# Recurrent stage: VectorE's dependent operations set apart by work of the next step

**Profiler page.** The page is one execution under the profiler, slowest core; times in us unless marked ns, Lnnn a source line. Parts: engine busy times, 40 slices in busy tenths (PEclk is TensorE's granted clock), DMA queues, the critical chain, the costliest instruction groups (busy, mean ns, idle before and its releaser), DMA issues.

```text
span 2088.5 us, 32058 instructions; the slowest of 8 cores (2080.2 to 2088.5 us)
## 1 busy us (share of the span) xinstructions
PE 1740.8 (83%) x10168; PEld 856.3 (41%) x10168; DVE 1084.9 (52%) x1576; ACT 937.3 (45%) x1751; POOL 408.2 (20%) x428
## 2 busy tenths in 40 slices
PE   3757778757787767999999997877776999999997
PEld 1323233323444444444444443444444444444443
DVE  6989788844666664222223113566666242333423
ACT  6787887644666652121222212566664222222210
POOL 2211111324332211010101014332320102020302
PEclk9878778766899988999999998999996999999999
DMA  9401212574656474530212077465555912130301
GB/s 192 85 21 36 81 41 76 108 192 91 142 104 134 79 155 92 98 121 1 92 30 79 33 119 132 88 124 119 106 107 117 177 56 91 31 112 7 101 25 61
DMA packets 115576, 190.75 MB, mean 91 GB/s; under 512 B 39890, under 2 KB 60882, under 8 KB 115412
## 3 DMA queue, kind: packets, MB, share of 16 engines
q1 hardware_dynamic: 77332, 129.35, 20.9%
q0 software_dynamic: 38080, 59.35, 19.5%
HBM read 193.48 MB, written 46.15 MB: 115 GB/s over the span
## 4 chain that ended last, share of the span: by engine, by line
PE 62%; DVE 16%; ACT 9%; issue 8%; DMA 2%; DVEq 1%; POOL 0%; ACTq 0%; SPq 0%; POOLq 0%
PE bg_l L734 15%; PE by_l L763 15%; PE ba_l L734 14%; PE psa_l L506 7%; PE psa_l L628 3%; PE psa_l L551 3%; DVE MX_l L1033 2%; ACT PRB_l L1419 2%; DVE SS_l L1019 2%; DMA YT_l<-ya 1%; DVE AA L930 1%; DVE BS L777 1%; ACT PTB_l L1431 1%; PE psa_l L573 1%; DVE PP L861 1%
## 5 line engine op out<-in xcount | busy, mean ns | idle before, releaser
L1167 DVE SCALAR_TENSOR_TENSOR HACT_l<-ba_l,SMW,GE_l 128x512 bf16<-128x512 f32 x168 | 126.2, 751 | 422.4 <-PE ba_l L734 401.4
L734 PE MATMUL bg_l<-HB_l,W1G_l 128*128 128x512 bf16 x1408 | 334.4, 381 | 0.0
L1520 ACT ACTIVATE GE_l<-bg_l,SMW 128x512 bf16<-128x512 f32 (+1 forms) x176 | 120.9, 687 | 449.8 <-PE bg_l L734 416.5
L734 PE MATMUL ba_l<-HB_l,W1G_l 128*128 128x512 bf16 x1344 | 317.5, 379 | 0.0
L763 PE MATMUL by_l<-W2P_l,HACT_l 128*128 128x512 bf16 x1408 | 307.3, 379 | 0.0
L506 PE MATMUL psa_l<-WQKV_l,HQ_l 128*128 128x512 bf16 x768 | 212.9, 430 | 4.8 <-DVE WR L807 3.7
L734 PEld LDWEIGHTS bg_l<-HB_l,W1G_l 128*128 128x128 bf16 x1408 | 137.8, 98 | 168.6 <-issue 4.3
L1033 DVE TENSOR_REDUCE MX_l<-psa_l 128x2 f32<-128x1280 f32 (+4 forms) x128 | 169.2, 1322 | 70.6 <-PE psa_l L556 39.4
L763 PEld LDWEIGHTS by_l<-W2P_l,HACT_l 128*128 128x128 bf16 x1408 | 136.8, 98 | 163.7
L1419 ACT ACTIVATE PRB_l<-psa_l,MX_l 128x640 bf16<-128x640 f32 (+4 forms) x256 | 183.8, 726 | 40.6 <-DVE MX_l L1033 36.4
L1779 POOL TENSOR_TENSOR YS_l<-YS_l,B2B_l 128x1024 f32<-128x1024 f32 x32 | 75.2, 2349 | 631.0 <-DMA YS_l<-yb 631.0
(11 more groups left out here) (155 smaller groups left out, 2390.9 us busy)
## 6 DMA issues: line engine op xcount, KB each, us to landing
W1G_l<-w1i POOLq DMA_DIRECT2D x10, 2048.0 KB, 20.0
YR_l<-ya SPq DMA_DIRECT2D x32, 512.0 KB, 4.3
yb<-YR_l SPq DMA_DIRECT2D x32, 512.0 KB, 2.8
YL_l<-yb SPq DMA_DIRECT2D x64, 256.0 KB, 5.7
YS_l<-yb SPq DMA_DIRECT2D x32, 512.0 KB, 3.5
W2P_l<-w2p POOLq DMA_DIRECT2D x10, 1024.0 KB, 33.7
YT_l<-ya POOLq DMA_DIRECT2D x64, 128.0 KB, 5.1
ya<-YS_l SPq DMA_DIRECT2D x16, 512.0 KB, 3.4
```

What stands on the lines that cost most here:

```text
L734: i = pe.matmul(bank[:], R.W1G[j // 4][:, kc, s_ % 8 * 128: s_ % 8 * 128 + 128], R.HB[:, kc, :], start=(kc == 0), stop=(kc == CH - 1))
L1167: v.scalar_tensor_tensor(R.HACT[pr, j, :], (R.BG if last else R.BA)[jp][pr, :], smw(f"b1i{l}")[pr, 2 * j:2 * j + 1], R.GE[pr, jp, :], ALU. ...
L1520: s.activation(R.GE[po, jp, :], R.BG[jp][pi, :], AF.Gelu, bias=smw(f"b1i{l}")[pi, bc:bc + 1]).then_inc(act_done.sem, act_done.tick("gelu", ...
```

**Timings so far.**

- time, median of 3: 2085.28 us (2084.43 to 2085.99)
- profiled execution: 2090.06 us, span of its slowest core 2088.5 us
- spans of the 8 cores: 2080.2 to 2088.5 us
- busy share of the span: TensorE, VectorE, ScalarE, GpSimd: 83%, 52%, 45%, 20%
- 110 to 250 us (140 us): VectorE, ScalarE, TensorE busy: 116.52, 110.79, 91.83 us
- 250 to 400 us (150 us): VectorE, ScalarE, TensorE busy: 129.48, 115.97, 114.04 us

**Computes.**

```python
h  = layernorm(x)
xk = h*tmk + h_prev*(1-tmk)                  # xv, xr alike
k, v, r = xk @ Wk.T, xv @ Wv.T, sigmoid(xr @ Wr.T)
# for each token t, state (aa, bb, pp), per channel:
ww = u + k_t;  p = max(pp, ww)
e1, e2 = exp(pp - p), exp(ww - p)
wkv_t = (e1*aa + e2*v_t) / (e1*bb + e2 + 1e-9)
ww2 = w + pp;  p2 = max(ww2, k_t)
e1b, e2b = exp(ww2 - p2), exp(k_t - p2)
aa, bb, pp = e1b*aa + e2b*v_t, e1b*bb + e2b, p2
out = (r * wkv) @ Wo.T
x   = x + layernorm(out)
y   = layernorm(x)                           # input of the attention layers
```

**Change tried.** The helpers are split (`stats_v` into `bn1_v`/`ag1_v` and `bn2_v`/`ag2_v`, `decay_v` into `pp_v`, `dd_v`, `d12_v`, `wkv_v` into `nq_v`, `wk_v`; `av`, `sv`, `nm` leave `state_v`), and `rwkv_v` calls them in another order. The operations, their tiles and their shapes stay. The numerator operations of step ps-1 now stand among the scans and clamps of step ps. The wait between the two `bn_stats` of a pair is gone, since they write different halves. GpSimd's copy of the carries of BB and AA waits for `av` instead of `nm`. ScalarE's, TensorE's and SyncE's lists are as before.

```diff
-        def stats_v(v, BS, MV, srcs, *name):
+        def bn1_v(v, t):
+            v.wait_ge(*xsem(t))
+            if t:
+                v.wait_ge(dve_done.sem, dve_done.at("m1", t - 1))
             for h in range(2):
-                if dve_done.n:
-                    v.wait_ge(dve_done.sem, dve_done.n)
-                v.bn_stats(BS[:, 6 * h:6 * h + 6], srcs[h]
-                           ).then_inc(dve_done.sem, dve_done.tick())
-            v.wait_ge(dve_done.sem, dve_done.n)
-            v.bn_aggr(MV, BS[:]).then_inc(dve_done.sem, dve_done.tick(*name))
+                v.bn_stats(BS1[:, 6 * h:6 * h + 6], xsrc(t)[:, 512 * h:512 * h + 512]
+                           ).then_inc(dve_done.sem, dve_done.tick("b1", t))
+
+        def ag1_v(v, t):
+            v.wait_ge(dve_done.sem, dve_done.at("b1", t))
+            v.bn_aggr(MV1[:, t, 0:2], BS1[:]
+                      ).then_inc(dve_done.sem, dve_done.tick("m1", t))
...
             for ps in range(NPS):
-                p = ps % 4
                 g = ps - 6
-                if ps < NPS:
-                    decay_v(v, ps)
-                if 0 <= g < NT:
-                    ln2_v(v, g)
-                if 1 <= ps <= NPS:
-                    wkv_v(v, ps - 1)
+                last = ps % 4 == 3 and ps + 1 < NPS
+                pp_v(v, ps, 0)
+                if ps:
+                    av_v(v, ps - 1)
+                pp_v(v, ps, 1)
+                if ps:
+                    sv_v(v, ps - 1)
+                dd_v(v, ps)
+                if ps:
+                    nm_v(v, ps - 1)
+                d12_v(v, ps)
+                if g >= 0:
+                    bn2_v(v, g)
+                if ps:
+                    nq_v(v, ps - 1)
+                if g >= 0:
+                    ag2_v(v, g)
+                if ps:
+                    wk_v(v, ps - 1)
                 if ps + 6 < NT:
-                    ln1_v(v, ps + 6)
-                last = p == 3 and ps + 1 < NPS
+                    bn1_v(v, ps + 6)
                 if last:
-                    dx_v(v, ps // 4 + 1)
-                if 0 <= g < NT and not last:
-                    z_v(v, g)
-                if ps < NPS:
-                    state_v(v, ps)
+                    dx_v(v, ps // 4 + 1, 0)
+                elif g >= 0:
+                    z_v(v, g, 0)
+                if ps + 6 < NT:
+                    ag1_v(v, ps + 6)
+                if last:
+                    dx_v(v, ps // 4 + 1, 1)
+                elif g >= 0:
+                    z_v(v, g, 1)
+                state_v(v, ps)
                 if last:
                     mix_v(v, 0, ps // 4 + 1)
-                    if 0 <= g < NT:
-                        z_v(v, g)
+                    if g >= 0:
+                        z_v(v, g, 0)
+                        z_v(v, g, 1)
                     mix_v(v, 1, ps // 4 + 1)
                     mix_v(v, 2, ps // 4 + 1)
-            wkv_v(v, NPS - 1)
-            ln2_v(v, 10)
+            av_v(v, NPS - 1)
+            bn2_v(v, 10)
+            sv_v(v, NPS - 1)
+            ag2_v(v, 10)
+            nm_v(v, NPS - 1)
+            nq_v(v, NPS - 1)
+            wk_v(v, NPS - 1)
             for g in range(10, NT):
                 if g + 1 < NT:
-                    ln2_v(v, g + 1)
-                z_v(v, g)
+                    bn2_v(v, g + 1)
+                z_v(v, g, 0)
+                if g + 1 < NT:
+                    ag2_v(v, g + 1)
+                z_v(v, g, 1)
                 x1_v(v, g)
...
             if ps:
-                g.wait_ge(dve_done.sem, dve_done.at("nm", ps - 1))
+                g.wait_ge(dve_done.sem, dve_done.at("av", ps - 1))
             g.tensor_copy(BB[:, :, 1:2], CBB[:, cs].unsqueeze(2)
                           ).then_inc(pool_done.sem, pool_done.tick("bi", ps))
```

More of the change, by code:

```diff
@@ L782, in ln1_v @@
[L782 to L787, removed]
-            v.wait_ge(pe_done.sem, pe_done.at("o", g, 1))
+                v.bn_stats(BS1[:, 6 * h:6 * h + 6], xsrc(t)[:, 512 * h:512 * h + 512]
[4 more added lines that the diff above has]
+                      ).then_inc(dve_done.sem, dve_done.tick("m1", t))
@@ L789, in ln2_v, with bn2_v, ag2_v @@
+        def bn2_v(v, g):
+            v.wait_ge(pe_done.sem, pe_done.at("o", g, 1))
+            if g:
+                v.wait_ge(dve_done.sem, dve_done.at("m2", g - 1))
+            for h in range(2):
+                v.bn_stats(BS2[:, 6 * h:6 * h + 6], po(g)[:, 512 * h:512 * h + 512]
+                           ).then_inc(dve_done.sem, dve_done.tick("b2", g))
+        def ag2_v(v, g):
             if g >= 4:
                 x1_made(v, g - 4)
-            stats_v(v, BS2, MV2[:, g % 4, 0:2], [po(g)[:, 0:512], po(g)[:, 512:1024]],
-                    "m2", g)
@@ L794, in z_v @@
[L794 to L809, removed]
+            v.wait_ge(dve_done.sem, dve_done.at("b2", g))
@@ new lines, in ag2_v, with z_v @@
+            v.bn_aggr(MV2[:, g % 4, 0:2], BS2[:]
+                      ).then_inc(dve_done.sem, dve_done.tick("m2", g))
+        def z_v(v, g, h):
+            if h == 0:
+                if g < 14:
+                    v.wait_ge(xb_in[g % 2], 16 * (g // 2 + 1))
+                v.wait_ge(act_done.sem, act_done.at("r2", g))
+                if g >= 12:
+                    v.wait_ge(pe_done.sem, pe_done.at("r", NPS - 1, 1))
+                elif g >= 2:
+                    v.wait_ge(act_done.sem, act_done.at("y0", g - 2))
+                    y0_landed(v, g - 2)
+                else:
+                    v.wait_ge(act_done.sem, act_done.at("h", 4 + g))
+            hs = slice(512 * h, 512 * h + 512)
+            v.scalar_tensor_tensor(zb(g)[:, hs], po(g)[:, hs], MV2[:, g % 4, 2:3],
+                                   xres(g)[:, hs], ALU.mult, ALU.add
+                                   ).then_inc(dve_done.sem, dve_done.tick("z", g, h))
@@ L819, in x1_v, with dx_v @@
                             ).then_inc(dve_done.sem, dve_done.tick("x1", g))
[L821 to L830, removed]
+        def dx_v(v, b, q):
+            if q == 0:
+                v.wait_ge(act_done.sem, act_done.at("ht", 4 * b + 3))
+                if b:
+                    v.wait_ge(pool_done.sem, pool_done.at("hc", b))
+                    v.wait_ge(act_done.sem, act_done.at("sc", 2, b - 1))
+            cs = slice(4 * q, 4 * q + 4)
+            v.tensor_tensor(DX[:, cs, :], H[:, b % 2, cs, 2:FT + 2],
+                            H[:, b % 2, cs, 1:FT + 1], ALU.subtract
+                            ).then_inc(dve_done.sem, dve_done.tick("dx", b, q))
         def mix_v(v, m, b):
@@ L851, in mix_v, with pp_v, dd_v @@
                                 ).then_inc(dve_done.sem, dve_done.tick("mix", m, b))
-        def decay_v(v, ps):
-            p = ps % 4
[L855 to L864, removed]
+        def pp_v(v, ps, j):
+            oc = 2 * (ps % 4) + j
+            v.wait_ge(pe_done.sem, pe_done.at("k", ps, j))
+            if ps and j == 0:
+                v.wait_ge(pool_done.sem, pool_done.at("po", ps - 1))
+                v.wait_ge(dve_done.sem, dve_done.at("dd", ps - 1))
+            v.tensor_tensor_scan(PP[:, j, 1:FT + 1],
+                                 smw("w")[:, oc:oc + 1].to_broadcast([128, FT]),
+                                 kpair(ps, j), CPP[:, oc:oc + 1], ALU.add, ALU.max
+                                 ).then_inc(dve_done.sem, dve_done.tick("pp", ps, j))
+        def dd_v(v, ps):
             v.wait_ge(pool_done.sem, pool_done.at("pi", ps))
@@ L872, in decay_v, with d12_v @@
                             ALU.subtract).then_inc(dve_done.sem, dve_done.tick("dd", ps))
+        def d12_v(v, ps):
+            p = ps % 4
             v.wait_ge(dve_done.sem, dve_done.at("dd", ps))
@@ L886, in decay_v, with nq_v @@
                                 ).then_inc(dve_done.sem, dve_done.tick("d2", ps, j))
-        def wkv_v(v, ps):
-            b, p, k = ps // 4, ps % 4, ps % 2
+        def nq_v(v, ps):
             v.wait_ge(act_done.sem, act_done.at("rq", ps))
@@ L893, in wkv_v, with wk_v @@
                             ).then_inc(dve_done.sem, dve_done.tick("nq", ps))
-            v.wait_ge(dve_done.sem, dve_done.at("nq", ps))
+        def wk_v(v, ps):
+            b, p, k = ps // 4, ps % 4, ps % 2
             v.wait_ge(act_done.sem, act_done.at("rg", ps, 1))
@@ L897, in wkv_v @@
                 v.wait_ge(pe_done.sem, pe_done.at("o", 4 * (b - 2) + 3, 1))
+            v.wait_ge(dve_done.sem, dve_done.at("nq", ps))
             v.tensor_tensor(WKVR[:, b % 2, 2 * p:2 * p + 2, :], UN[:], RG[:, k], ALU.mult
@@ L905, in state_v @@
                 v.wait_ge(pool_done.sem, pool_done.at("bo", ps - 1))
-                v.wait_ge(dve_done.sem, dve_done.at("nm", ps - 1))
             for j in range(2):
@@ L932, in state_v, with av_v, sv_v, nm_v @@
                                      ).then_inc(dve_done.sem, dve_done.tick("aa", ps, j))
+        def av_v(v, ps):
             v.wait_ge(pool_done.sem, pool_done.at("ai", ps))
```

(14 more changed lines are left out.)

**Forecast.** VectorE's list was taken to bound the recurrent stage: about 8.5 us from seven early steps plus 2 from four late ones, less 3.5 at three boundaries, gives 7 us. Predicted 2078.5 us, range 2073 to 2086.

**Outcome.** New time over old: 0.9933, so faster.

The kernel after takes 2072.36 us against 2085.92 us for the kernel before in the same comparison. The ratio is 0.9933, 95% interval 0.9921 to 0.9945: faster by 0.67%, about 14 us. (A few executions in which one die runs at a lower clock are left out of all ratios.)

A forecast was written before the change was run, and what follows sets the result against it.

The forecast's parts named there:

- VectorE limits the stage: Recurrent stage: VectorE's list bounds it, with gaps only where an operation waits for its predecessor or for ScalarE.
- The change leaves VectorE's busy time alone: VectorE in the recurrent stage: the change closes gaps and leaves busy time as it was.
- The gaps from the AA scan to DD, put at 0.4 us: Ordinary step, AA scan to DD's end: 6.15 us including 0.4 gaps falls to 5.05 us, 1.1 us less.
- the eleven ordinary steps that the prediction counted: Steps 1, 2, 3, 5, 6, 7, 9 and 10, 11, 13, 14, numbered by the DD at which each ends.
- the forecast of 7 us: Sum by the last step: about 8.5 us from early steps plus 2 from late ones, less 3.5 at boundaries.
- 1.0 to 1.5 us for each of seven early steps, together 8.5: Steps 1, 2, 3, 5, 6, 7, 9: saving ahead of DD, nm mostly fitting into VectorE's existing waits behind it.
- 0.5 us for each of four late steps: Steps 10, 11, 13, 14: 0.5 us saved each, together 2, as nothing fills the wait for ScalarE's reciprocal root.
- The forecast that `nm` and `nq` delay ScalarE's root: Late steps: nm and nq, 1.38 us, stand ahead of the aggregate, so ScalarE's reciprocal root starts later.
- A loss of 1.2 us at each of three block boundaries: Block boundaries: av, sv, nm no longer fill waits for ScalarE's scaling; about 1.2 us lost each, 3.5 in all.
- The end of the stage hangs on the weight load that follows v of the last step: Stage end: weight loads start when TensorE has made v of the last step, move with it, and later stages follow.
- The other side (ScalarE limits more steps, +4 us): Eleven ordinary steps: nm and nq ahead of ScalarE's inputs cost 1 us each; +4 us net, 2089.5 us; slower 0.06.

**Why the kernel got faster by twice what was predicted.**

The main cause: VectorE sets the pace of the ordinary steps of the recurrent stage, and every operation that waits for the one just before it cost it 0.18 to 0.34 us: 0.19 where that wait stood last in the code, 0.26 with one further wait behind it, 0.34 with two. The change puts an independent operation into most of these places. In a step that VectorE limits alone the time fell from 18.01 to 16.26 us with the same operations. The rows account for it: 0.82 us from the waits ahead of the three numerator products `av`, `sv`, `nm` and of DD, 0.33 ahead of the clamp, 0.37 ahead of the two halves of the statistics, 0.07 each ahead of `wk` and of the BB scan, and 0.09 from rows that became a little shorter.

Moving the three numerator products alone made the kernel 10.2 us faster, of the 14, and the stage (from its first DD to its last AA scan) 12.0 us shorter, of 15.1. Taking only this move out of the finished kernel lost 9.8 us and 12.0 us. Putting back two waits per pair of statistics, with the order left alone, made such a step 0.40 us longer and the stage 3.5 us. A faster granted clock of TensorE is not the cause: cores at 0.77 and at 0.85 took the same time in these steps within one execution.

Point by point:

- **VectorE limits the stage: right.** The stage got 15.1 us shorter by the order of VectorE's list and its waits, and the later stages followed (1632.1 and 1630.7 us from the first attention product to the end).
- **The change leaves VectorE's busy time alone: wrong as the profile counts it.** It fell from 1084.9 to 1069.6 us, 13.1 us of it by overlap between neighbours, which the prediction put at nothing.
- **The gaps from the AA scan to DD, put at 0.4 us: the step that failed.** The prediction took the idle time between the rows for the whole cost of a wait, and the sum of durations, 2.45 + 1.22 + 1.38 = 5.05 us to the end of DD, for the floor. But neighbours without a wait overlap by 0.08 to 0.09 us, so that the stretch comes out at 4.66 us (73.11 to 77.77). DD starts 7.38 us behind AA before and 5.90 us after: 1.48 us saved and not 1.1, in ten of the eleven ordinary steps that the prediction counted, so that this term explains about 4 of the 8 us between the forecast of 7 us and the 15.1 us of the stage (an estimate). The overlap could be read before: of the kernel before, `nm` at 74.66 lasts 0.69 us and the next scan starts at 75.27, 0.08 us before its end.
- **1.0 to 1.5 us for each of seven early steps, together 8.5: mis-sized.** They gave 12.8 us (1.48, 1.75, 1.75, 1.56, 1.75, 2.35, 2.15). Behind DD the third product costs 0.60 us, and the waits ahead of the clamp and of both halves of the statistics give more than that back: from DD to the BB scan 0.27 us are saved with one pair of statistics, and 0.9 in the two early steps with two pairs. Where the BB scan waits for ScalarE anyway (1.48 and 1.56 us) nearly nothing is saved behind DD.
- **0.5 us for each of four late steps: too low, and one step left out.** These four were to give 2 us and gave 4.1 (1.37, 0, 1.47, 1.29). The forecast that `nm` and `nq` delay ScalarE's root was right in kind, but not in size. The two products take 1.20 us between DD and the aggregate, and the waits removed there give back 0.94 us (0.34 clamp, 0.40 statistics, 0.20 aggregate). These are the rows of the last step, before:

```profile
387.11 1.22 DVE L870 TENSOR_TENSOR DD<-PP,pk 128x1024 f32<-128x1024 f32 x1 [0.17 <-DVE PP L861]
...
391.95 0.21 DVE L780 BATCH_NORM_AGGREGATE MV<-BS 128x2 f32<-128x12 f32 x1
```

and after:

```profile
372.99 1.22 DVE L877 TENSOR_TENSOR DD<-PP,pk 128x1024 f32<-128x1024 f32 x1
...
378.10 0.20 DVE L798 BATCH_NORM_AGGREGATE MV<-BS 128x2 f32<-128x12 f32 x1
378.29 0.69 DVE L910 TENSOR_TENSOR WKVR<-UN,RG 128x1024 bf16<-128x1024 bf16 x1
380.50 1.41 DVE L814 SCALAR_TENSOR_TENSOR Z<-po,MV,XB 128x512 f32<-128x512 f32 x2 [1.52 <-ACT MV L1255]
```

  The aggregate ends 5.05 us behind the start of DD before and 5.31 us after, 0.26 us later. The wait ahead of Z grows from 0.61 to 1.52 us, yet the BB scan starts only 0.19 us later behind DD, against 1.48 us saved ahead of it: 1.29 us a step. The prediction also counted eleven ordinary steps where there are twelve; the one left out gave 1.29 us. Step 10 (from the eleventh DD to the twelfth) gave nothing on five of the eight cores, and 0.7 us or a little more on three: its Z waits 2.18 us, and ScalarE has no pause there. Its rows after:

```profile
258.76 1.22 DVE L877 TENSOR_TENSOR DD<-PP,pk 128x1024 f32<-128x1024 f32 x1 [0.29 <-POOL PP L1615]
...
267.60 1.41 DVE L814 SCALAR_TENSOR_TENSOR Z<-po,MV,XB 128x512 f32<-128x512 f32 x2 [2.18 <-ACT MV L1255]
```

- **A loss of 1.2 us at each of three block boundaries: nearly right in size, in part for another reason.** The reason given was that the numerator products filled time ahead of waits for ScalarE's scaling and now lie behind them. The boundaries lost 0.88, 1.38 and 1.01 us. With the products back ahead of the mixes, 0.9 us returned from AA to DD at the first and at the third boundary, as the reason given would have it; at the second nothing did, since ScalarE sets the time there. What putting them back is worth in the kernel's time stays open: the ratios to the kernel before are 0.9919 with them and 0.9933 without, with overlapping intervals; the stage became 2.0 us shorter.
- **The end of the stage hangs on the weight load that follows v of the last step: the times moved as forecast, the reason is not shown.** The load was issued 14.6 us earlier and the first attention product began 15.5 us earlier. But no run changed the load alone, and the chain of work that ended last does not name it. It goes from the last AA scan to GpSimd's transfer of YT_l, and from that to the load of XB and the last output products. The long piece of that chain, before and after:

```profile
405.25 29.95 DMA YT_l<-ya
...
391.33 32.70 DMA YT_l<-ya
```

  The weight load, issued at 391.0 us and landed 30.5 us later in the kernel before, is under way during this transfer. Whether it is what makes it long stays open.
- **The other side (ScalarE limits more steps, +4 us): did not happen.** It limits the second boundary, step 10 on most cores, and sets the BB scan in the late steps, but there too the saving ahead of DD remained.

The Trainium skill, page "VectorE: DVE Perf Modes", section "The DRAIN you can't avoid", reports eight VectorE copies that took the same time with a semaphore after each as with one at the end. Here every operation signals a semaphore in both kernels, so no run tests the signal. What cost time is the wait for the operation just before, and there the traces decide: two `bn_stats` took 1.49 us with the waits and 1.28 us without. The Trainium skill, page "Perfetto Trace Analysis", section "DVE / Act Engine Instruction (TENSOR_ADD, Activation, etc)", puts the spread of the semaphore's update behind the end of the reported window. The traces agree: 0.10 to 0.11 us of idle stand behind the row's end where the next operation waits for it alone.

**What to carry to other kernels.**

To price a wait between neighbours on one engine, compare start to start with a pair that has no wait, not only the idle time in the row: here nearly half of the cost was lost overlap, which the page counts as busy. On an engine that sets the pace, put one independent operation between each dependent pair, and wait for the value that is needed rather than for the latest tick. Where two dependent operations must stay neighbours, try putting the wait that clears last behind the others; the rows here suggest 0.07 us for each wait behind it, and no run tested it by itself. Work that fills the time ahead of another engine's result should stay there: check each block boundary by itself, and look for steps in which the other engine has no pause left, since a gain there turns into waiting.

**What the runs showed of the hardware.**

- In the recurrent stage VectorE starts an operation whose waits are long met 0.08 to 0.09 us before the recorded end of the one ahead. Behind the short aggregate (0.20 us) it is between 0.09 us before the end and 0.03 us after it, by the operation that follows.
- An operation that waits for the one ahead starts 0.10 to 0.11 us after its recorded end when that wait is the last one: bf16 products, statistics, DD and the clamp of step 0, both f32. With one further wait behind it, the idle time is 0.17 us (DD from step 1 on, `wk` in steps 1 to 8), with two 0.24 to 0.25 us (the clamp from step 1 on, `wk` in the later steps).
- The recorded busy time of VectorE fell by 15.3 us with the same 1576 instructions, from 1084.9 to 1069.6 us, 13.1 us of it by overlap. The loss of overlap is thus hidden in busy time.
- Steps that VectorE limits took 17.61 to 17.62 us on cores with a mean granted TensorE clock of 0.77 and of 0.85 in one execution.
